# Writing out all group loops of a two-layer graph network, and a sender histogram with 7 and 9 bit digits made by four engines

## What was changed

`rounds` now writes out every step. The digits of the sender id become 7 bits (128 values) and 9 bits (392 values). The low digit is still a one-hot tile from VectorE. The high digit of each tile is made in one of three ways: as a one-hot by VectorE (tiles 0 and 1 of each group), as a step of signs by ScalarE (tile 2, and tile 3 of even groups), or as a clamp to two neighbouring values by GpSimd (tile 3 of odd groups). Each way is accumulated in a bank of its own; at the end, differences of neighbouring columns turn steps and clamps into counts. There are four copies of the tiles in place of two, the high digits in memory that the gathers use later. The receiver histogram of the path that is not taken changes likewise.

```diff
-LOW = 256
+LOW = P
 HIGH = ROWS // LOW
+MID = HIGH // 2
...
-        low_hot = sb("low_hot", [P, 2, LOW, T], bf16)
-        high_hot = sb("high_hot", [P, 2, HIGH, T], bf16)
+        low_hot = sb("low_hot", [P, 4, LOW, T], bf16)
...
+        high_hot = gath[:, :, :, :].rearrange("p s j f -> p (s j f)")[:, 0:2 * T * (HIGH + 1)].bitcast(
+            bf16).rearrange("p (s j h) -> p s j h", s=4, j=T)
...
         def rounds(eng, step, lag):
-            full = GROUPS // U
-            for i in range(PEEL):
-                for u in range(U):
-                    step(i, u)
-            with eng.Fori(PEEL, full) as i:
-                for u in range(U):
-                    step(i, u)
-            for s in range(full * U, GROUPS + lag):
+            for s in range(GROUPS + lag):
                 step(s // U, s % U)
...
-        def one_hots(dve, n, k):
...
-            need(dve, S["hist_done"], g + (k * GROUPS - 1))
-            at = bass.ds(g * T, T)
-            for hot, part, size in ((low_hot, 2 * k, LOW), (high_hot, 2 * k + 1, HIGH)):
-                ins = V.tensor_tensor(hot[:, slot % 2, :, :], count4[:, 0:size, :],
-                                      digits[:, part, at].unsqueeze(1).to_broadcast([P, size, T]),
-                                      ALU.is_equal)
-            ins.then_inc(S["hot_rdy"], 1)
...
+        BY_ACT = ((2, 3), (2,))
+        BY_POOL = ((), (3,))
+        def low_hots(g):
+            return nc.vector.tensor_tensor(
+                low_hot[:, g % 4, :, :], count4[:, :, :],
+                low_digit[:, g * T:g * T + T].unsqueeze(1).to_broadcast([P, LOW, T]), ALU.is_equal)
+        def high_one_hot(g, j):
+            return nc.vector.tensor_scalar(high_hot[:, g % 4, j, 0:HIGH], count[:, 0, 0:HIGH],
+                                           high_digit[:, g * T + j:g * T + j + 1], None, ALU.is_equal)
+        def count_matmul(out, g, j, size, first, last):
+            return nc.tensor.matmul(out[:, 0:size], low_hot[:, g % 4, :, j], high_hot[:, g % 4, j, 0:size],
+                                    start=first, stop=last, skip_group_check=True)
...
 # GpSimd, ahead of the node stage
+            pool.wait_ge(S["clamp_rdy"], 1)
+            for g in range(1, GROUPS, 2):
+                need(pool, S["hist_done"], g - 3)
+                for j in BY_POOL[1]:
+                    at = g * T + j
+                    G.tensor_scalar(high_hot[:, g % 4, j, :], count[:, 1, :], clamp_at[:, 0, at:at + 1],
+                                    clamp_at[:, 1, at:at + 1], ALU.min, ALU.max).then_inc(S["clamp_hot"], 1)
...
 # VectorE
+            V.tensor_scalar(sign_at[:, :], high_digit[:, :], -1.0, -0.5, ALU.mult, ALU.add).then_inc(S["sign_rdy"], 1)
+            V.tensor_scalar(clamp_at[:, 0, :], high_digit[:, :], 1.0 - MID, None, ALU.add)
+            V.tensor_scalar(clamp_at[:, 1, :], high_digit[:, :], -float(MID), None, ALU.add)
+            link(V.tensor_copy(count[:, 0, :], iota[:, 0:HIGH + 1]))
+            V.tensor_scalar(count[:, 1, :], iota[:, 0:HIGH + 1], -float(MID), None, ALU.add).then_inc(
+                S["clamp_rdy"], 1)
+            for g in range(GROUPS):
+                need(dve, S["hist_done"], g - 3)
+                low_hots(g)
+                for j in range(T):
+                    if j not in BY_ACT[g % 2] + BY_POOL[g % 2]:
+                        ins = high_one_hot(g, j)
+                ins.then_inc(S["hot_rdy"], 1)
...
-            degrees(0, 0, 1.0, ALU.add).then_inc(S["deg_sum"], 1)
+            link(V.tensor_copy(count_clamp[:, :], bank[3][:, 0:HIGH + 1]))
+            link(V.scalar_tensor_tensor(count_steps[:, :], bank[1][:, 0:HIGH + 1], 0.5, count_clamp[:, :],
+                                        ALU.mult, ALU.add))
+            link(V.tensor_tensor(count_clamp[:, 0:HIGH], count_steps[:, 1:], count_steps[:, 0:HIGH], ALU.subtract))
+            V.scalar_tensor_tensor(deg[:, 0, :], count_clamp[:, 0:HIGH], 1.0, bank[2][:, 0:HIGH],
+                                   ALU.add, ALU.add).then_inc(S["deg_sum"], 1)
...
 # TensorE
+            for g in range(GROUPS):
+                pe.wait_ge(S["hot_rdy"], g + 1)
+                act_tiles, pool_tiles = BY_ACT[g % 2], BY_POOL[g % 2]
+                for j in range(T):
+                    if j == act_tiles[0]:
+                        pe.wait_ge(S["sign_hot"], g + 1)
+                    if j in pool_tiles:
+                        pe.wait_ge(S["clamp_hot"], g // 2 + 1)
+                    if j in act_tiles:
+                        ins = count_matmul(bank[1], g, j, HIGH + 1, g == 0 and j == act_tiles[0], g == GROUPS - 1)
+                    elif j in pool_tiles:
+                        ins = count_matmul(bank[3], g, j, HIGH + 1, g == 1, g == GROUPS - 1)
+                    else:
+                        ins = count_matmul(bank[2], g, j, HIGH, g == 0 and j == 0, g == GROUPS - 1 and j == 1)
+                ins.then_inc(S["hist_done"], 1)
...
 # ScalarE
+            act.wait_ge(S["sign_rdy"], 1)
+            for g in range(GROUPS):
+                need(act, S["hist_done"], g - 3)
+                for j in BY_ACT[g % 2]:
+                    at = g * T + j
+                    ins = A(high_hot[:, g % 4, j, :], iota[:, 0:HIGH + 1], ACT.Sign, bias=sign_at[:, at:at + 1])
+                ins.then_inc(S["sign_hot"], 1)
```

More of the change, by code:

```diff
@@ L91, in gnn_kernel @@
         part_i = sb("part_i", [P, TILES], i32)
-        digits = sb("digits", [P, 4, TILES], f16)
+        count = sb("count", [P, 2, HIGH + 1], f16)
+        low_digit = sb("low_digit", [P, TILES], f16)
+        high_digit = sb("high_digit", [P, TILES])
+        sign_at = sb("sign_at", [P, TILES])
+        clamp_at = sb("clamp_at", [P, 2, TILES])
         c_send = sb("c_send", [P, TILES])
@@ L174, in gnn_kernel @@
         inv = sb("inv", [P, 4, T])
+        count_clamp = x1[:, :, :, :].rearrange("p s j f -> p (s j f)")[:, 2 * D * T:2 * D * T + HIGH + 1]
+        count_steps = x1[:, :, :, :].rearrange("p s j f -> p (s j f)")[:, 3 * D * T:3 * D * T + HIGH + 1]
         K98 = TILES // 4
@@ L185, in gnn_kernel @@
         names = """consts_in idx_in order_in started_rdy chosen_rdy rel_psum rel_used bias_rdy setup ones_rdy a_psum a_rdy order_chain wide_rdy runs_in runs_rdy runs_psum idx_rdy bad_psum flag_rdy tables_rdy deg_sum deg_sqrt
-            hot_rdy hist_done x_in0 x_in1 x_in2 x_in3 n_bn n_stats n_sd n_rs n_coef n_h n_tp n_hT n_mm
+            hot_rdy sign_rdy clamp_rdy sign_hot clamp_hot hist_done x_in0 x_in1 x_in2 x_in3 n_bn n_stats n_sd n_rs n_coef n_h n_tp n_hT n_mm
             n_evac n_col t0_out0 t0_out1 t0_out2 t0_out3
@@ L264, in ring_places, with split_ids @@
                 after(V.tensor_scalar(ring_at[:, layer, :], offs[:, :], float(size), None, ALU.mult))
-        def split_ids(after, k, ids):
+        def split_ids(after, ids):
             V = nc.vector
[L269 to L272, removed]
@@ L274, in one_hots @@
-        def one_hots(dve, n, k):
-            V = nc.vector
-            g, slot, r = n
-            need(dve, S["hist_done"], g + (k * GROUPS - 1))
-            at = bass.ds(g * T, T)
-            for hot, part, size in ((low_hot, 2 * k, LOW), (high_hot, 2 * k + 1, HIGH)):
-                ins = V.tensor_tensor(hot[:, slot % 2, :, :], count4[:, 0:size, :],
-                                      digits[:, part, at].unsqueeze(1).to_broadcast([P, size, T]),
-                                      ALU.is_equal)
-            ins.then_inc(S["hot_rdy"], 1)
@@ L286, in histogram @@
[L286 to L304, removed]
+            after(V.tensor_single_scalar(part_i[:, :], ids[:, :], LOW - 1, ALU.bitwise_and))
+            after(V.tensor_copy(low_digit[:, :], part_i[:, :]))
+            after(V.tensor_single_scalar(part_i[:, :], ids[:, :], 7, ALU.logical_shift_right))
@@ new lines, in split_ids @@
+            after(V.tensor_copy(high_digit[:, :], part_i[:, :]))
+        BY_ACT = ((2, 3), (2,))
[7 more added lines that the diff above has]
+                                           high_digit[:, g * T + j:g * T + j + 1], None, ALU.is_equal)
@@ L400, in general_vector @@
                 after(V.tensor_copy(dst_f[:, :], dst_i[:, :]))
[L401 to L408, removed]
+                split_ids(after, dst_i)
+                for g in range(GROUPS):
+                    dve.wait_ge(S["hist_done"], GROUPS + g - 3)
+                    low_hots(g)
+                    for j in range(T):
+                        ins = high_one_hot(g, j)
+                    ins.then_inc(S["hot_rdy"], 1)
                 dve.wait_ge(S["hist_done"], 2 * GROUPS)
-                degrees(1, 1, 1.0, ALU.add)
-                degrees(1, 2, 1.0, ALU.max).then_inc(S["deg_sum"], 1)
+                V.tensor_scalar(deg[:, 1, :], bank[3][:, 0:HIGH], 1.0, None, ALU.add)
+                V.tensor_scalar(deg[:, 2, :], bank[3][:, 0:HIGH], 1.0, None, ALU.max).then_inc(S["deg_sum"], 1)
                 dve.wait_ge(S["deg_sum"], 3)
@@ L490, in general_products @@
             if layer == 0:
```

(15 more changed lines are left out.)

## The computation

```python
h = relu(layernorm(x))
transf = h @ W_node + b_node
edg = edge_attr @ W_edge + b_edge
sender_degree = segment_sum(ones, src) + 1        # a histogram of src
receiver_degree = segment_sum(ones, dst) + 1
norm = rsqrt(sender_degree)[src] * rsqrt(receiver_degree)[dst]
agg = segment_sum(norm * relu(transf[src] + edg), dst)
x = x + relu(agg + relu(transf + root) / receiver_degree)

h = relu(layernorm(x))
deg = segment_sum(ones, dst)
n = clip(deg, 1) ** -0.5
agg = segment_sum((h * n)[src], dst) * n
out = concat([h, agg]) @ weight + bias
x = x + out / norm2(out)
```

## Where the time went without the edit

| what | value |
|---|---|
| time, median of 3 | 1530.5 us (1528.68 to 1531.53) |
| the profiled execution: its own time, its span | 1530.37 us, 1528.3 us |
| busy: PE, DVE, ACT, POOL | 1283.5, 1165.6, 922.4, 983.4 us |
| sender histogram, first to last matmul | 10.8 to about 157 us |
| node stage; set-up of layer 0 | 157 to about 347 us; to about 385 us |
| layer 0 (L925: one step per group) | steps at 401.8 to 971.7 us |
| L925 from step to step inside one turn | 510.03 to 547.51 us in 7 steps: 5.35 us |
| L925 across a turn of the loop | 499.81 to 510.03 us |
| L925 in the written-out groups | 401.80 to 494.40 us in 17 steps: 5.45 us |
| layer 1 (L947: one step per group) | steps at 1019.6 to 1521.9 us |
| DMA share, 460 to 500 us and 500 to 800 us | 0.93 and 0.87 |
| moved by the instruction queues (q14, q8) | 0.71 and 0.48 MB |

### Its profile

How to read it: one execution, slowest core, us unless ns; L and a number is a source line. 1 busy time by engine, 2 the same in 40 slices (tenths; PEclk the granted TensorE clock), 3 DMA queues, 4 the chain that set the end, 5 groups by cost and what they waited for, 6 DMA issues and landing times.

```text
span 1528.3 us, 41081 instructions
## 1 busy us (share of the span) xinstructions
PE 1283.5 (84%) x8866; PEld 1037.9 (68%) x8867; DVE 1165.6 (76%) x4329; ACT 922.4 (60%) x3289; POOL 983.4 (64%) x1278
## 2 busy tenths in 40 slices
PE   7999699994988777877768778179998998988987
PEld 4555577772766555655556556179988888888987
DVE  7777767668588777787778778448887788778887
ACT  0000477771577766676667667446776677677776
POOL 0000699996777777766667660277777777777771
PEclk9999799997999999998999999579999999999999
DMA  4000498883799888988889887415555555555553
GB/s 119 0 0 0 140 287 281 281 261 108 226 306 278 267 263 262 285 262 248 247 269 276 247 247 236 158 51 148 160 150 149 147 153 146 146 149 144 156 146 109
DMA packets 267774, 286.92 MB, mean 188 GB/s; under 512 B 27227, under 2 KB 179654, under 8 KB 267658
## 3 DMA queue, kind: packets, MB, share of 16 engines
q1 hardware_dynamic: 148490, 131.12, 29.4%
q10 hardware_dynamic: 94080, 102.99, 19.5%
q0 software_dynamic: 25088, 51.63, 14.0%
HBM read 182.66 MB, written 102.96 MB: 187 GB/s over the span
## 4 chain that ended last, share of the span: by engine, by line
PE 28%; DVE 22%; POOL 20%; issue 20%; DVEq 4%; DMA 3%; ACT 1%; ACTq 1%; SPq 0%; POOLq 0%
POOL ring L626 12%; PE bank L292 9%; POOL h L644 8%; PE bank L1048 7%; PE bank L1092 7%; DVE v L911 5%; DVE bnst L934 4%; DVE x L925 4%; DMA ring<-table,src_use 3%; DVE pick L859 2%; DVEq L852 1%; PE bank L1170 1%; DVE mv L896 1%; PE bank L1172 1%; DVE scales L892 1%
## 5 line engine op out<-in xcount | busy, mean ns | idle before, releaser
L1092 PE MATMUL bank<-ring,pick 128*128 x3344 | 443.8, 289 | 181.1 <-DVE v L911 115.2
L1092 PEld LDWEIGHTS bank<-ring,pick 128*128 128x128 f32 x3344 | 413.9, 200 | 264.5 <-issue 263.9
L626 POOL DMA_INDIRECT ring<-table,src_use x392 | 397.9, 1015 | 184.0 <-issue 174.8
L626 POOL DMA_INDIRECT gath<-table,src_use x392 | 400.7, 1022 | 165.6 <-issue 119.6
L859 DVE TENSOR_TENSOR pick<-iota,rel 128x512 f32<-128x512 f32 x418 | 270.1, 690 | 195.4 <-PE bank L1092 144.6
L644 POOL TENSOR_SCALAR h<-xb,rs,nb 128x128 f32<-128x128 f32 x392 | 173.1, 454 | 164.9 <-DVE nb L762 164.8
L1251 ACT ACTIVATE q<-ya,scales 128x128 f32<-128x128 f32 x392 | 125.4, 390 | 168.9 <-DVE scales L892 166.3
L1311 ACT ACTIVATE agg<-bank,scales 128x128 f32<-128x128 f32 x392 | 112.1, 368 | 153.4 <-PE bank L1092 152.7
L1283 ACT ACTIVATE h<-x,bi,sc 128x128 f32<-128x128 f32 x392 | 161.4, 493 | 0.6 <-ACT h L1283 0.5
L1048 PE MATMUL bank<-w,hT 128*128 128x128 f32 x784 | 155.5, 280 | 7.1 <-issue 4.9
L1048 PE MATMUL bank<-w,aT 128*128 128x128 f32 x784 | 151.6, 275 | 0.0
(11 more groups left out here) (121 smaller groups left out, 2007.6 us busy)
## 6 DMA issues: line engine op xcount, KB each, us to landing
xb<-in_x SPq DMA_DIRECT2D x196, 256.0 KB, 4.5
table<-ya ACTq DMA_DIRECT2D x98, 258.0 KB, 3.7
ya<-table SPq DMA_DIRECT2D x98, 258.0 KB, 4.0
edge<-in_edgeT SPq DMA_DIRECT2D x98, 256.0 KB
x_dram<-x ACTq DMA_DIRECT2D x98, 256.0 KB, 2.9
table<-h ACTq DMA_DIRECT2D x98, 256.0 KB
xb<-x_dram SPq DMA_DIRECT2D x98, 256.0 KB
out<-x ACTq DMA_DIRECT2D x98, 256.0 KB
```

The source lines that it names most:

```text
L626: pool.indirect_dma_start(out=dst, out_offset=None, in_=table, in_offset=bass.IndirectOffsetOnAxis(ap=col, axis=0)).then_inc(landed, 16)
L1092: return mm(out[:, j * apart:j * apart + w], pick[:, par, k * T + j, :], ring_flat[:, k * w:][:, bass.ds(place[j], w)], start=k == 0 and j ...
```

## Measured

Run time went down by 7.8%.

The changed kernel takes 1411.03 us (1409.08 to 1414.58) against 1531.01 us: 120 us less, a ratio of 0.922 (95% interval 0.9197 to 0.9244). It is faster, and inside the forecast range.

| stretch | before | after | gain | forecast |
|---|---|---|---|---|
| start to the first `h` of the node stage (histogram and its ends) | 164.8 | 114.1 | 50.7 | 42 |
| node stage, first to last `h` | 182.1 | 182.3 | -0.2 | 0 |
| set-up of layer 0 | 54.9 | 55.7 | -0.8 | 0 |
| layer 0, first to last residual add | 569.9 | 503.6 | 66.3 | 43 |
| set-up of layer 1 | 47.9 | 46.3 | 1.6 | 0 |

The account below looks back on a forecast made before the run. Bounds: a VectorE-TensorE cycle in the histogram, issue at loop turns in layer 0, GpSimd in the node stage, gathers in layer 1. Gains of 42 + 43 + 10 = 95 us gave 1435 us, between 1405 and 1465.

Parts of the forecast that it names:

- The jumps of layer 0: Layer 0: each loop turn stretches one step from 5.35 to 10.2 us; nine turns at 4.8 us, 43 us gained.
- The steps inside a turn: Layer 0: the 16 written-out groups ahead of the loop run at the looped pace; no gain counted beyond the turns.
- The histogram: Sender histogram: a group goes from about 1.5 to 1.0 us, 46 us less, 4 us given back; about 42 us gained.
- the forecast 230 ns: Sender histogram, TensorE: a weight load with 392 columns takes about 230 ns, so 0.92 us for a group.
- Layer 1 and the node stage: Layer 1: held by gathers, turns mostly absorbed, some 10 us gained; node stage: GpSimd always busy, nothing gained.
- The strongest rival: All engines: straight-line code fetched too slowly under busy DMA, over 1 us on each of 294 group steps, 1600 us; slower 0.04.

## Afterwards

### Why the prediction was right in direction and range, and 25 us short

The main cause of the 120 us is the written-out loops: alone they brought the kernel from 1531 to 1453.5 us, most of it in layer 0 (569.9 to 502.6 us). The second is the new histogram, which alone brought it to 1483.4 us (first step of the node stage at 114.2 instead of 164.8 us). The two add up but for some 5 us. The forecast had gains of 42 us in the histogram, 43 in layer 0 and 10 in layer 1; in the two traces they were 50.7, 66.3 and 3.5 us.

**The jumps of layer 0: right.** The forecast was nine turns at 4.8 us, 43 us. The nine steps across a turn took 10.53 us in the mean against 5.40 for the others, which makes 9 x 5.13 = 46 us, and they are gone. With 5 turns of 16 groups in place of 10 of 8, layer 0 took 27 us less. VectorE's issue time at a jump stayed at 3 to 4.4 us though the turn was twice as long. The Trainium skill, "Runtime: NRT & Kernel Launch", section "Instruction fetch mechanics", says that straight code is fetched ahead, while a taken branch to a page that isn't in the window waits until it has been fetched. The trace agrees in that VectorE's nine longest waits for issue, 3.7 us in the mean, stand at the nine jumps; that the fetch is what fills them no run here shows.

**The steps inside a turn: the step that failed.** The forecast read the 17 steps from 401.8 to 494.4 us, 5.45 us in the mean, as written-out groups, and concluded that written-out steps run at the looped pace. Only the first 11 groups belong to written-out code there, because the residual add of a group is done five steps of the program after its start; the others were already in the loop. The first ten steps took 5.22 us in the mean in that same trace, the next seven, inside the first turn, 5.61. Written out everywhere, steps took 5.19 us in the mean instead of 5.40, and the shortest 4.7: 97 x 0.21 = 20 us that the sum did not hold, and nearly all by which layer 0 was undersized (66 instead of 43 us). With only the loops of the old kernel written out the mean step was 5.18 us, so new buffer places have no part in it. With turns of 16 groups the steps inside a turn still took 5.5 us, so it is not the jumps either. Nor is it TensorE's clock: before, 60 steps inside a turn at a granted clock of 1.00 took 5.49 us in the mean, and the nine right behind a jump, at 0.50 to 0.71, 5.37; after, 63 steps of the same groups at 1.00 took 4.99.

What the trace does show is where the time went. VectorE is busy for 4.6 us of such a step in both kernels; its idle time went from 0.85 to 0.64 us. In the turn from 510 to 547 us the chain of waits runs over VectorE, and 28.0% of it is issue. Looped code has register arithmetic for addresses and counts that written-out code has not, and that would fit; no run takes it out by itself, so this cause is argued and not shown. A new limit appeared: the weight loads hardly waited for gathers before (0.3 us in 400 us) and now do for 57 us, at a DMA share of 0.96.

**The histogram: the size near, the mechanism wrong.** The forecast had 42 us, measured are 50.7: 97 steps from 1.477 to 0.929 us are 53 us, less about 2.4 us for a longer set-up and end. The forecast held that TensorE streams the same 1,568 columns a group in both, and took 147 ns for a load with 196 columns, an eighth of the 1.18 us that eight weight loads span. That span ends with the eighth load, so it leaves out the rest of the last matmul. From start to start the matmuls are 0.177 us apart, so eight take 1.42 of the 1.48 us, and TensorE itself was the limit: once the loops alone were written out, a group took 1.425 us. After the change a load with 392 columns takes 0.17 us, not the forecast 230 ns. What freed TensorE is the layout: the columns of one tile now adjoin. With the four tiles' high digits interleaved again, and nothing else changed, the matmuls of a group started 0.35 instead of 0.17 us apart, 1.40 us of TensorE's time a group, which is the pace of before; that kernel took 1486.4 us, the slower writes of VectorE and ScalarE included. Halving the number of matmuls gave nothing by itself. The new limit is VectorE, which the forecast had rightly at 0.8 to 1.0 us a group; it is busy 40 of 40 us at 0.93. That the 42 us came near is therefore in part luck: the layout, on which the gain hangs, was no term of the forecast.

**The clamps by GpSimd** are worth nothing: with VectorE making those digits itself the kernel took 1410.4 us against 1411.0. A pair of compares takes 0.55 us, one pair for each clamp 0.80 us, and three compares 0.79 us once the clamps are gone, so each clamp costs VectorE the compare that it saves: the one compare that runs across the clamp's end takes 0.57 instead of 0.31 us. The Trainium skill, "GPSIMD Engine Reference", section "8. Key points", says that GpSimd shares its SBUF interfaces with VectorE and that they contend in some forms of VectorE's instructions; the measured 0.25 us agrees, but which interface it is no run here shows.

**Layer 1 and the node stage.** Forecast 10 and 0 us, measured 3.5 and -0.2. The node stage stays with GpSimd, busy 100 of 100 us. In layer 1 the gathers still take 392 x 1001 ns with 153 us of idle time between them, 143 of it issue. That they hide nearly all that the turns had cost is the reading of the forecast, and it stays a reading: with turns of 16 groups layer 1 gained 6.8 us, more than with none, and why is open.

**The strongest rival**, that straight code would be fetched too slowly under a busy DMA, did not come: the instruction queues moved 2.53 instead of 1.19 MB in all, and layer 0 has no step over 8.2 us. Its price did not add up either: over 1 us on each of 294 steps is more than 294 us, and 1600 us is 165 above the forecast.

### What to carry to other kernels

Count a loop twice: the jump (here 3.5 to 5 us a turn in a stage where several engines turn together), and the steps inside it, which cost more than written-out ones here; take the second from stretches that are certainly one or the other, step by step on the engine that is read. Take the pace of matmuls from the starts of neighbouring ones, never from the span of a row of weight loads divided by their count. Lay out what TensorE streams so that the columns of one matmul adjoin, even if several tiles are made by one instruction; before work is moved to GpSimd, look whether VectorE's instructions beside it grow.

### What the hardware showed that was not expected

- Moving columns in bf16, 8 bytes apart, stream at about half the rate of adjoining ones: 196 in 0.177 us, 392 in 0.35 us, against 392 adjoining ones in 0.17 us at a granted clock of 1.00. At a granted clock of 0.50 the interleaved pitch was the same 0.35 us. The Trainium skill, "SBUF — State Buffer", section "Door 1: The DMA port swizzle (why `[64,N]` ≈ `[32,N]`)", says that two hits in a line of 16 bytes give full bandwidth, so that a stride of 8 bytes would be free; for TensorE's moving operand the measurement differs, and it decides.
- Writes of 2 bytes that lie 8 bytes apart took a compare on VectorE with no clamp ending beside it from 0.31 to 0.67 us and a step on ScalarE from 615 to 1174 ns.
- A clamp on GpSimd (1.5 us) slowed one compare on VectorE, the one running across the clamp's end, from 0.31 to 0.57 us, in 48 of 49 cases; 90 compares wholly inside a clamp kept their 0.31 us.
- VectorE's issue time at a jump stayed at 3 to 4.4 us when the turn was twice as long, and what a turn added to its step fell from 5.1 to 3.5 us.
